# Fetched table rows: a scale on ScalarE and a pairwise sum on VectorE, in place of sixteen multiply-adds on VectorE

## The edit

Once eight rows have landed, ScalarE multiplies each of them by its weight in place (16 instructions per unit). VectorE adds the scaled rows in pairs, in place: four and four rows in one instruction of 512 columns, then two and two (256), then one and one (128) into `kvg` or `odd_sum`, and at the end the two sums as before. So 17 VectorE instructions per unit become 7, and 16 ScalarE instructions are new. The buffer of rows is free again after the last of the three additions. The costs in the build-time play, its two settings `AHEAD` and `LATE` and all target slots are new, so the order of the side work changes on every engine.

```diff
--- before.py
+++ after.py
@@ -142,7 +142,10 @@
 
 def unit_steps(n):
     s = [("G", ("rows", n, k), ROW_US, *((("rows", n, k - 1),) if k else ())) for k in range(TOPK)]
-    s += [("V", ("weigh", n, k), .2, ("rows", n, k // HALF * HALF + HALF - 1)) for k in range(TOPK)]
+    for half in range(2):
+        k0 = HALF * half
+        s += [("A", ("scale", n, k0 + k), .29, ("rows", n, k0 + HALF - 1)) for k in range(HALF)]
+        s += [("V", ("sum4", n, half), .6, ("scale", n, k0 + HALF - 1)), ("V", ("sum2", n, half), .33), ("V", ("sum1", n, half), .2)]
     return s + [("V", ("kvg", n), .2)]
 
 
@@ -180,8 +183,8 @@
 DENSE = {"A": .472, "V": .464}
 LAG = {"T": .2, "A": .14, "V": .14, "G": .15}
 LANDING = 2.5
-AHEAD = 18
-LATE = {"T": 0, "A": 4, "V": 2}
+AHEAD = 12
+LATE = {"T": 1, "A": 3, "V": 0}
 
 
 def needs(thread, name):
@@ -207,10 +210,12 @@
     if thread == "fetch":
         n, k = name[1], name[2] if len(name) > 2 else 0
         if name[0] == "rows" and k % HALF == 0:
-            free = [("fetch", ("weigh", (n - 1) % UNITS, k + HALF - 1), -(n == 0))]
+            free = [("fetch", ("sum1", (n - 1) % UNITS, k // HALF), -(n == 0))]
             return free + [("top", ("index", UNIT[n][0] // 4, UNIT[n][1]), 0)] * (k == 0)
-        if name[0] == "weigh" and k == 0:
-            return [("top", ("wnorm", UNIT[n][0] // 4, UNIT[n][1]), 0)] + [("back", ("pv2", UNIT[n][0]), -1)] * (UNIT[n][1] == 0)
+        if name[0] == "scale" and k == 0:
+            return [("top", ("wnorm", UNIT[n][0] // 4, UNIT[n][1]), 0)]
+        if name == ("sum1", n, 0) and UNIT[n][1] == 0:
+            return [("back", ("pv2", UNIT[n][0]), -1)]
     if thread == "combo":
         if name[0] == "combo":
             return [("combo", ("combo_T", name[1] - 2), -(name[1] % NC < 2)), ("top", ("keep_hi", SUMMED[name[1] % NC // COMBOS] // 4, NT - 1), 0)]
@@ -241,11 +246,11 @@
     return lanes
 
 
-BACK_SLOTS = ((41, 74), (68, 104), (93, 115), (126, 153), (124, 153), (170, 190), (6, 24), (10, 44))
-KEEP_SLOTS = ((15, 32), (25, 28))
-FRONT_SLOTS = ((65, 100), (77, 180), (1, 73))
-TOP_SLOTS = ((74, 191), (0, 61))
-FETCH_SLOTS = ((0, 117), (134, 156))
+BACK_SLOTS = ((37, 67), (77, 97), (98, 113), (121, 131), (130, 162), (161, 190), (13, 28), (11, 27))
+KEEP_SLOTS = ((38, 54), (52, 81))
+FRONT_SLOTS = ((75, 78), (101, 177), (15, 70))
+TOP_SLOTS = ((78, 183), (0, 76))
+FETCH_SLOTS = ((5, 121), (119, 191))
 
 
 def timeline_of(kind, told=None):
@@ -506,7 +511,7 @@
 
 
         done = {(t, e): sem(f"{t}_{e}") for t in ("front", "top", "back") for e in "TVAG"}
-        done["fetch", "V"] = sem("fetch_V")
+        done["fetch", "V"], done["fetch", "A"] = sem("fetch_V"), sem("fetch_A")
         rows_landed = [sem("rows_landed0"), sem("rows_landed1")]
         combo_done = {e: sem(f"combo_{e}") for e in "GTA"}
         pair_scores, pair_exps, pair_weights, pair_sums = sem("pair_scores"), sem("pair_exps"), sem("pair_weights"), sem("pair_sums")
@@ -785,7 +790,7 @@
                 if k == 0:
                     after_alone(pool, "top", "V", "index", h // 4, it, b=b)
                 if k % HALF == 0:
-                    after_alone(pool, "fetch", "V", "weigh", (n - 1) % UNITS, k + HALF - 1, b=b - (n == 0))
+                    after_alone(pool, "fetch", "V", "sum1", (n - 1) % UNITS, k // HALF, b=b - (n == 0))
                 g.indirect_dma_start(out=picked_rows[:, k, :], out_offset=None, in_=kv_table[:, :],
                                      in_offset=bass.IndirectOffsetOnAxis(ap=row_index[:, FETCHED.index(h), it, k:k + 1], axis=0)).then_inc(rows_landed[k // HALF], 16)
 
@@ -1170,6 +1175,14 @@
             def flush(b):
                 kv_copy(b, len(SUMMED) - 1)
 
+            def scale(b, n, k):
+                h, it = UNIT[n]
+                if k == 0:
+                    act.wait_ge(*reached("top", "V", "wnorm", h // 4, it, b=b))
+                if k % HALF == 0:
+                    act.wait_ge(rows_landed[k // HALF], 16 * HALF * (b * UNITS + n + 1))
+                copy(picked_rows[:, k, :], picked_rows[:, k, :], done["fetch", "A"], scale=wkn[:, FETCHED.index(h), it, k:k + 1])
+
             def knt(b, h):
                 act.wait_ge(*reached("back", "T", "knt", h, b=b))
                 r = slice(64 * (h % 2), 64 * (h % 2) + 64)
@@ -1197,7 +1210,7 @@
             eneg_ = small[:, 6:12]
             run(act, "A", {("front", "eneg"): eneg, ("front", "h1"): h1_, ("front", "xnt"): xnt, ("front", "v"): v, ("front", "q"): q,
                            ("front", "k"): k, ("front", "p"): p, ("front", "ptc"): ptc, ("front", "o1t"): o1t, ("top", "qpk"): qpk,
-                           ("top", "sim"): sim, ("top", "wexp"): wexp, ("top", "hi"): hi, ("top", "keep_hi"): keep_hi, ("combo", "combo"): combo, ("back", "knt"): knt,
+                           ("top", "sim"): sim, ("top", "wexp"): wexp, ("top", "hi"): hi, ("top", "keep_hi"): keep_hi, ("combo", "combo"): combo, ("fetch", "scale"): scale, ("back", "knt"): knt,
                            ("back", "q2"): q2, ("back", "p2"): p2, ("back", "ptc2"): ptc2, ("back", "o2t"): o2t}, dense, flush)
 
 
@@ -1523,32 +1536,32 @@
             def wnorm(b, gr, it):
                 dve.wait_ge(*reached("top", "V", "rzk", gr, it, b=b))
                 hh = 4 * it + LOCAL[gr][0]
+                after(dve, "fetch", "A", "scale", UNIT.index((4 * gr + LOCAL[gr][0], it)), TOPK - 1, b=b - 1)
                 V.tensor_scalar(wkn[:, gr, it, :], wke[:, gr, hh, :], rzk[:, gr, hh:hh + 1], None, ALU.mult).then_inc(tV, 1)
 
 
-            def weigh(b, n, k):
+            def sum4(b, n, half):
+                k = HALF * half
+                dve.wait_ge(*reached("fetch", "A", "scale", n, k + HALF - 1, b=b))
+                V.tensor_tensor(picked_rows[:, k:k + 4, :], picked_rows[:, k:k + 4, :], picked_rows[:, k + 4:k + 8, :], ALU.add).then_inc(done["fetch", "V"], 1)
+
+            def sum2(b, n, half):
+                k = HALF * half
+                dve.wait_ge(*reached("fetch", "V", "sum4", n, half, b=b))
+                V.tensor_tensor(picked_rows[:, k:k + 2, :], picked_rows[:, k:k + 2, :], picked_rows[:, k + 2:k + 4, :], ALU.add).then_inc(done["fetch", "V"], 1)
+
+            def sum1(b, n, half):
                 h, it = UNIT[n]
-                i = FETCHED.index(h)
-                acc = odd_sum[:, :] if k % 2 else kvg[:, i, it, :]
-                w = wkn[:, i, it, k:k + 1]
-                if k == 0:
-                    dve.wait_ge(*reached("top", "V", "wnorm", h // 4, it, b=b))
-                    if it == 0:
-                        after(dve, "back", "T", "pv2", h, b=b - 1)
-                if k % HALF == 0:
-                    dve.wait_ge(rows_landed[k // HALF], 16 * HALF * (b * UNITS + n + 1))
-                if k < 2:
-                    if k == 1:
-                        after(dve, "fetch", "V", "kvg", (n - 1) % UNITS, b=b - (n == 0))
-                    V.tensor_scalar(acc, picked_rows[:, k, :], w, None, ALU.mult).then_inc(done["fetch", "V"], 1)
-                else:
-                    dve.wait_ge(*reached("fetch", "V", "weigh", n, k - 2, b=b))
-                    V.scalar_tensor_tensor(out=acc, in0=picked_rows[:, k, :], scalar=w, in1=acc, op0=ALU.mult, op1=ALU.add).then_inc(done["fetch", "V"], 1)
+                k = HALF * half
+                dve.wait_ge(*reached("fetch", "V", "sum2", n, half, b=b))
+                if half == 0 and it == 0:
+                    after(dve, "back", "T", "pv2", h, b=b - 1)
+                V.tensor_tensor(odd_sum[:, :] if half else kvg[:, FETCHED.index(h), it, :], picked_rows[:, k, :], picked_rows[:, k + 1, :], ALU.add).then_inc(done["fetch", "V"], 1)
 
             def kvg_(b, n):
                 h, it = UNIT[n]
                 i = FETCHED.index(h)
-                dve.wait_ge(*reached("fetch", "V", "weigh", n, TOPK - 1, b=b))
+                dve.wait_ge(*reached("fetch", "V", "sum1", n, 1, b=b))
                 V.tensor_tensor(kvg[:, i, it, :], kvg[:, i, it, :], odd_sum[:, :], ALU.add).then_inc(done["fetch", "V"], 1)
 
             def dense(b, u):
@@ -1600,7 +1613,7 @@
                            ("top", "max_c"): max_c, ("top", "cmax_a"): cmax_a, ("top", "ccut_a"): ccut_a,
                            ("top", "cmax_b"): cmax_b, ("top", "ccut_b"): ccut_b, ("top", "cmax_c"): cmax_c, ("top", "mid"): mid,
                            ("top", "floor"): floor, ("top", "thr"): thr, ("top", "diff"): diff, ("top", "zk"): zk_,
-                           ("top", "rzk"): rzk_, ("top", "wnorm"): wnorm, ("fetch", "weigh"): weigh, ("fetch", "kvg"): kvg_, ("top", "off1"): off1, ("top", "off0"): off0,
+                           ("top", "rzk"): rzk_, ("top", "wnorm"): wnorm, ("fetch", "sum4"): sum4, ("fetch", "sum2"): sum2, ("fetch", "sum1"): sum1, ("fetch", "kvg"): kvg_, ("top", "off1"): off1, ("top", "off0"): off0,
                            ("back", "kvn"): kvn, ("back", "low2"): low2_, ("back", "rz2"): rz2_,
```

## The program it belongs to

```python
kv_scores, indices = _pk(x, Wq_pk, pk_keys)          # 16 weights and 16 row numbers per token and head
ind = indices + offsets[None, None, :, None]
k = jnp.einsum('bnhk,bnhkd->bnhd', kv_scores, keys_table[ind])
v = jnp.einsum('bnhk,bnhkd->bnhd', kv_scores, values_table[ind])
sim = jnp.einsum('bihd,bjhd->bhij', q, k)
sim = jnp.where(causal, sim, neg)
attn = jax.nn.softmax(sim, axis=-1)
out = jnp.einsum('bhij,bjhd->bhid', attn, v)
```

## Where the time went without the edit

| | before |
|---|---|
| time, median of 3 runs | 4920.84 us |
| time of the profiled execution | 4918.53 us |
| its span | 4916.7 us |
| PE (TensorE matmul) busy | 4392.0 us (89%) |
| DVE (VectorE) busy | 4086.6 us (83%) |
| ACT (ScalarE) busy | 2879.1 us (59%) |
| POOL (GpSimd) busy | 2747.1 us (56%) |
| share of the chain that ended last | PE 60%, DVE 18%, issue 11%, POOL 4%, ACT 3% |

### Profiler output for the unedited kernel

The page is one execution under the profiler, slowest core; times in us unless marked ns, Lnnn a source line. Parts: engine busy times, 40 slices in busy tenths (PEclk is TensorE's granted clock), DMA queues, the critical chain, the costliest instruction groups (busy, mean ns, idle before and its releaser), DMA issues.

```text
span 4916.7 us, 92098 instructions
## 1 busy us (share of the span) xinstructions
PE 4392.0 (89%) x21206; PEld 2725.6 (55%) x21206; DVE 4086.6 (83%) x16778; ACT 2879.1 (59%) x6609; POOL 2747.1 (56%) x3172
## 2 busy tenths in 40 slices
PE   3438999999999999999999999999999999999998
PEld 2325655555565555556555555555556555556555
DVE  2349888888988888898888898888899888889984
ACT  1116666656666665666666566665656666566665
POOL 2146556565655657465555656555665565666660
PEclk9959999999999999999999999999999999999998
DMA  5001010010101001010101101010110000011110
GB/s 115 2 20 26 23 24 23 23 29 22 25 22 24 23 24 29 19 29 19 27 21 26 27 21 27 20 24 24 26 26 23 24 24 23 24 25 26 26 27 5
DMA packets 148909, 125.09 MB, mean 25 GB/s; under 512 B 114246, under 2 KB 122054, under 8 KB 148294
## 3 DMA queue, kind: packets, MB, share of 16 engines
q0 software_dynamic: 122880, 100.09, 8.5%
q1 hardware_dynamic: 25414, 18.33, 1.8%
HBM read 114.59 MB, written 1.54 MB: 24 GB/s over the span
## 4 chain that ended last, share of the span: by engine, by line
PE 60%; DVE 18%; issue 11%; POOL 4%; ACT 3%; DMA 1%; DVEq 1%; SPq 0%; ACTq 0%; POOLq 0%
PE bank L956 26%; PE bank L962 7%; PE bank L1014 4%; DVE weight L1556 3%; PE bank L897 2%; POOL picked_rows L789 2%; PE bank L1031 2%; DVE odd_sum L1546 2%; PE bank L883 2%; DVE kvg L1546 2%; PE bank L936 2%; ACT weight L1159 2%; PE bank L927 2%; PE bank L832 1%; DVE norms L1251 1%
## 5 line engine op out<-in xcount | busy, mean ns | idle before, releaser
L956 PE MATMUL bank<-weight,table 128*128 128x375 f32 x6144 | 2582.0, 503 | 198.8 <-DVE weight L1556 191.9
L1159 ACT ACTIVATE weight<-bank,shift 128x375 f32<-128x375 f32 x3072 | 1744.4, 574 | 1070.0 <-PE bank L962 1059.8
L789 POOL DMA_INDIRECT picked_rows<-in_kv_table_dram,row_index x1536 | 1881.8, 1225 | 692.8 <-issue 414.3
L1556 DVE SCALAR_TENSOR_TENSOR weight<-bank,weight 128x375 f32<-128x375 f32 x3072 | 1655.7, 541 | 322.3 <-ACT weight L1159 297.2
L956 PEld LDWEIGHTS bank<-weight,table 128*128 128x128 f32 x6144 | 1089.0, 197 | 670.0 <-DVE weight L1556 484.2
L962 PE MATMUL bank<-halves,sel 128*128 128x375 f16 x3072 | 1024.1, 333 | 37.5 <-issue 35.7
L775 POOL COPY quarter<-sims 125x384 f16<-125x384 f16 x384 | 202.9, 531 | 550.5 <-PE bank L944 509.2
L962 PEld LDWEIGHTS bank<-halves,sel 128*128 128x128 f16 x3072 | 332.0, 108 | 288.1 <-issue 118.5
L1059 ACT ACTIVATE attn<-bank 125x375 f16<-125x375 f32 (+1 forms) x448 | 217.6, 486 | 271.2 <-PE bank L897 237.3
L756 POOL TENSOR_TENSOR sims<-sims,off 125x384 f32<-125x384 f32 x96 | 88.9, 926 | 346.9 <-DVE off L1442 346.8
L1014 PE MATMUL bank<-knT,q2T 64*125 64x125 f32 (+2 forms) x768 | 265.7, 426 | 12.3 <-ACT prob2T L1059 9.9
(11 more groups left out here) (191 smaller groups left out, 6526.6 us busy)
## 6 DMA issues: line engine op xcount, KB each, us to landing
picked_rows<-in_kv_table_dram,row_index POOLq DMA_INDIRECT x1536, 3.4
table<-in_kv_table_dram SPq DMA_DIRECT2D x48, 256.0 KB, 17.6
xin<-in_x_dram SPq DMA_DIRECT2D x16, 187.5 KB
out_dram<-result SPq DMA_DIRECT2D x16, 93.8 KB
hankel<-kvT SPq DMA_DIRECT2D x8, 61.5 KB
w_pk<-in_L_ffn_Wq_pk_dram SPq DMA_DIRECT2D x1, 128.0 KB
w_q<-in_L_ffn_Wq_dram SPq DMA_DIRECT2D x1, 128.0 KB
w_o<-in_L_ffn_Wo_dram SPq DMA_DIRECT2D x1, 128.0 KB
```

Source lines behind the costliest of these rows:

```text
L789: g.indirect_dma_start(out=picked_rows[:, k, :], out_offset=None, in_=kv_table[:, :], in_offset=bass.IndirectOffsetOnAxis(ap=row_index[:, ...
L956: mm(kv_bank[:, 0:PICKED], t, weight[:, u % 4, :], start=(tile == 0), stop=(tile == PER_HEAD - 1)).then_inc(pair_sums, 1)
L1159: nc.scalar.activation(weight[:, u % 4, :], score_bank(u)[:, 0:PICKED], ACT.Exp, bias=shift[:, :]).then_inc(pair_exps, 1)
L1556: V.scalar_tensor_tensor(out=weight[:, u % 4, :], in0=score_bank(u)[:, 0:PICKED], scalar=0.0, in1=weight[:, u % 4, :], op0=ALU.is_ge, op1= ...
```

## A guess before measuring

TensorE was taken to bound the kernel, with VectorE's queue costing it time. Waits shortened by 60 to 90 us, less perhaps 20 given back, made about 55 us less: 4865 us, 8 times in 10 between 4790 and 4950.

## Timing with the edit

The edit saved 3.0% of the run time.

| | before | after |
|---|---|---|
| time, median | 4918.90 us (4 runs) | 4773.15 us (4 runs, 4769.5 to 4777.89) |
| ratio, 95% interval | | 0.9702 (0.9685 to 0.9718) |
| span of the profiled execution | 4916.7 us | 4769.3 us |
| TensorE busy / not busy | 4392.0 / 524.7 us | 4293.9 / 475.4 us |
| VectorE busy | 4086.6 us | 3925.3 us |

The change makes the kernel 146 us faster, 3.0%.

The account below looks back on a forecast made before the run.

Parts of the forecast that it names:

- the right mechanism for TensorE's waits: VectorE's masking ends TensorE's largest gap, 191.9 us in all, so VectorE's queue costs time although TensorE bounds the kernel.
- TensorE's work doesn't change, so only its waits can shrink: In the steady part, at most TensorE's idle time can be won: 6%, some 270 us over 4300 us.
- 60 to 90 us: TensorE's waits that VectorE ends: VectorE's relief takes about a third off them, saving this much.
- the exponentials that scaled rows delay: In ScalarE's list, scaled rows delay some exponentials and with them the masking, giving back perhaps 20 us.
- a relief of 315 us: On VectorE, some 585 us of multiply-adds and plain products removed, 268 us of sums added; near 7% of the steady part.
- The lengths of the two wider sums: VectorE's added sums at 256 and 512 columns, estimated at 420 and 690 ns each.
- the narrow ones: VectorE's added sums at 128 columns, taken as 285 ns each.
- 430 us of work from 0.28 us each: ScalarE gains 1,536 products, reaching some 67% of the span: it has room, with little on the path setting the end.
- The strongest way to the slower side: In ScalarE's in-order list, late rows and eight scales block exponentials over 2 us; about 4960 us; slower given 0.20.

## Review

### Why the prediction was too small

The prediction had the right mechanism for TensorE's waits and left the larger part of the gain out. The cause of the gain is the relief of VectorE, by 161 us of busy time, together with a new order of the side work in which ScalarE's new instructions cost next to nothing. It shows as 49 us less idle time of TensorE and as 98 us less time in its matmuls, because their clock was higher.

- **The step that failed is "TensorE's work doesn't change, so only its waits can shrink".** It put the time of the matmuls at no change. Of the 147 us that the span lost, 98 us are TensorE's busy time, with the same 21,206 matmuls: it spent some 343 us at half clock where it had spent 531 us. The Trainium skill, page "TensorE: Matmul & The Clock Gate", section "Part 1: The HAM clock gate (the "warmup" mystery)", says that the clock gate goes by how busy the array has lately been; by that rule fewer gaps give a faster clock, and the trace agrees in that the clock rose from 0.946 to 0.964 as idle time fell from 525 to 475 us. But idle time alone doesn't set the clock: the changed kernel with its widest sum computed twice idles 544 us at 0.961, the kernel before 525 us at 0.946. The new placement under the old arithmetic took 61 us off the busy time and only 8 us off the idle time; why its gaps cost less clock was not shown.
- **The waits themselves came out as added up, in part by luck.** The prediction took 60 to 90 us off the waits that VectorE ends, gave 20 back for the exponentials that scaled rows delay, and so had 55 us. TensorE's waits that VectorE ended fell by 64 us, those that ScalarE ended rose by 18 us, and idle time fell by 49 us. But the 60 to 90 us were a third taken for a relief of 315 us, and the relief was half as large: a us off VectorE shortens these waits about twice as much as the prediction had it. With only the multiply-adds narrowed, 147 us less of VectorE's busy time took 83 us off them.
- **The relief was mis-sized, twice too large.** The prediction added up durations, 585 us removed and 268 us added, and got 315 us. By the trace it is 578 less 280 us, and the busy time fell by 161 us, since an instruction overlaps its neighbours and 960 fewer of them overlap less. Of these 161 us the new placement alone gives 43 and the arithmetic 118. The lengths of the two wider sums were right, 698 and 418 ns against 690 and 420; the narrow ones took 310 to 378 ns against 285.
- **What the relief is worth in time.** With VectorE's multiply-adds narrowed to 16 of 128 columns and nothing else changed, 147 us less of its busy time made the kernel 150 us faster, 1.0 us per us: 84 us of idle time and 61 us of TensorE's busy time. With 110 us of work added to VectorE in the changed kernel, it lost 91 us, 0.8 us per us. The prediction's 60 to 90 us for 315 us are about 0.25 us per us.
- **The placement was left out of the sum.** With the old arithmetic, the new placement alone took 70 us off. With the new arithmetic and the old placement the kernel took 4949.5 us, 28 us slower than before: the change without its placement would have been a loss. The two don't add up: +28 and -70 us alone, -146 us together. So no fixed share of the gain belongs to either.
- **The cost of ScalarE's new work.** The prediction had 430 us of work from 0.28 us each. The scales took 0.39 us each, but overlap, and busy time rose by 375 us. In the new placement the scales cost nothing that can be measured (leaving 14 of 16 out did not make the kernel faster); in the old one leaving them out gained 82 us. The strongest way to the slower side, about 4960 us because scales hold up the exponentials and late rows block them, gives nearly the 4949.5 us of the old placement. There TensorE's waits that ScalarE ended rose from 39.7 to 131.7 us, and ScalarE waited 92.3 us for rows. Leaving out 14 of 16 scales brought the first of these only back to 95.1 us, so the scales' own time is less than half of it.

So it is shown that VectorE's load in this part of the work sets the kernel's time in either placement, and that the new placement keeps ScalarE from using the relief up again. Which part of the placement does it, the target slots or the two settings, was not tried, and why it raises the clock stays open.

### What to carry to other kernels

Take an engine's load from its busy time or from the distance between starts, never from the sum of durations: neighbours overlap, and taking many short instructions out gives back less than their durations. Where TensorE is busy over 90% of the steady part and one other engine ends most of its waits (here 331.5 of 515 us), that engine can still set the time almost one to one. Forecast TensorE's busy time as well as its idle time, since its matmuls get faster or slower with the clock. Work moved to an engine with room (here 59% busy) is free only where that engine's order is made for it; move the work and the order together, and measure each alone.

### What the runs showed of the hardware

TensorE's clock moved the time as much as its idle time did: the same 21,206 matmuls had a busy time between 4293.9 and 4423.1 us over these kernels, with mean clocks of 0.964 and 0.938. With the new placement alone the busy time fell by 61 us and the idle time by 8 us; with VectorE's multiply-adds alone made narrower they fell by 61 and 84 us. On VectorE, where nothing lay between them, one multiply-add of 128 columns that depended on the one before the last started every 0.26 us at a duration of 0.35 us, while pair sums in a chain started 0.72 and 0.46 us apart at durations of 0.69 and 0.42 us.
